# One increment per group of products, made by a drain, and two PSUM banks for spread gates

**Profiler page.** How to read it: one execution, slowest core, us unless ns; L and a number is a source line. 1 busy time by engine, 2 the same in 40 slices (tenths; PEclk the granted TensorE clock), 3 DMA queues, 4 the chain that set the end, 5 groups by cost and what they waited for, 6 DMA issues and landing times.

```text
span 7219.9 us, 67440 instructions
## 1 busy us (share of the span) xinstructions
PE 3959.1 (55%) x19408; PEld 1330.3 (18%) x19408; DVE 4184.1 (58%) x4795; ACT 2866.7 (40%) x3766; POOL 3630.1 (50%) x3444
## 2 busy tenths in 40 slices
PE   0011110499999999999999991000000002888988
PEld 0011110133333333333333330000000000222222
DVE  8999999555555555555555557941111013666666
ACT  0010001577777777777777771100000001544444
POOL 3000000000007777777777778877777775644451
PEclk9965555699999999999999995555555555987788
DMA  1000000011112222222222223321211112322222
GB/s 51 0 0 0 0 0 22 21 30 30 30 30 41 48 44 49 44 49 38 50 44 46 44 49 112 124 60 37 44 26 42 34 36 44 71 60 59 51 68 53
DMA packets 287256, 303.47 MB, mean 42 GB/s; under 512 B 178301, under 2 KB 242024, under 8 KB 286184
## 3 DMA queue, kind: packets, MB, share of 16 engines
q1 hardware_dynamic: 145848, 226.51, 10.3%
q0 software_dynamic: 107840, 72.05, 7.4%
q10 hardware_dynamic: 33280, 1.18, 0.3%
HBM read 139.76 MB, written 140.87 MB: 39 GB/s over the span
## 4 chain that ended last, share of the span: by engine, by line
POOL 40%; PE 16%; issue 14%; DVE 5%; DMA 3%; ACT 3%; DVEq 0%; SPq 0%; ACTq 0%; POOLq 0%
POOL rows L1080 39%; PE acc L1209 4%; PE up L1301 3%; DMA rows<-htab_d,cidx 3%; PE eacc L1289 3%; PE gram L1228 2%; PE gram L1229 2%; PE gb L1309 2%; DVE hg L1823 1%; ACT hid L1464 1%; ACT L1464 1%; ACT rel L1396 0%; PE misc L1156 0%; DVE res L1813 0%; PE misc L1183 0%
## 5 line engine op out<-in xcount | busy, mean ns | idle before, releaser
L1080 POOL DMA_INDIRECT rows<-htab_d,cidx x2624 | 2947.2, 1123 | 837.6 <-issue 771.6
L1584 DVE TENSOR_TENSOR s<-rel 128x1024 f32<-128x1024 f32 (+1 forms) x960 | 1071.6, 1118 | 1336.3 <-ACT rel L1396 1331.3
L1396 ACT ACTIVATE rel<-gram 128x1024 f32<-128x1024 f32 (+1 forms) x1440 | 1343.9, 940 | 727.1 <-PE gram L1229 684.9
L1209 PE MATMUL acc<-s,gT 128*64 128x512 f32 (+1 forms) x5760 | 1435.2, 577 | 0.0
L1228 PE MATMUL gram<-hl 128*128 128x512 f16 (+1 forms) x2880 | 1034.7, 365 | 89.8 <-ACT rel L1396 51.1
L1229 PE MATMUL gram<-hl,lh 128*128 128x512 f16 (+1 forms) x2880 | 1020.7, 360 | 0.0
L1265 PE MATMUL tailsT<-ident,tails 128*20 128x128 f32 x24 | 4.8, 392 | 1642.5 <-DVE tails L1710 1642.5
L241 PE MATMUL turned<-ident,edges 128*128 128x128 f32 x544 | 100.3, 366 | 1006.6 <-DVEq L358 1006.6
L1433 ACT ACTIVATE FX<-X 128x656 f32<-128x656 f32 x32 | 24.0, 749 | 1569.3 <-DVE X L1680 1569.3
L1133 POOL DMA_INDIRECT R<-seg_d,nidx x576 | 549.0, 953 | 191.9 <-issue 165.5
L1045 POOL MEMSET mean<- 64x64 f32 x1 | 0.1, 144 | 1272.6 <-POOLq L90 1272.6
(11 more groups left out here) (330 smaller groups left out, 4687.6 us busy)
## 6 DMA issues: line engine op xcount, KB each, us to landing
rows<-htab_d,cidx POOLq DMA_INDIRECT x2624
raw_d<-rows POOLq DMA_DIRECT2D x32, 984.0 KB
got<-raw_d SPq DMA_DIRECT2D x32, 984.0 KB, 5.3
seg_d<-got SPq DMA_DIRECT2D x32, 984.0 KB, 3.9
lh<-hl SPq DMA_DIRECT2D x64, 288.0 KB, 4.1
x_d<-x SPq DMA_DIRECT2D x32, 576.0 KB, 3.1
tn_d<-tf SPq DMA_DIRECT2D x32, 576.0 KB, 2.8
tne<-tn_d SPq DMA_DIRECT2D x32, 576.0 KB
```

The costliest lines, as they stand in the source:

```text
L1080: pool.indirect_dma_start(out=rows[:, c % 2, j, :], out_offset=None, in_=n.htab, in_offset=bass.IndirectOffsetOnAxis(ap=cidx[:, c % 2, j:j ...
L1209: last = pe.matmul(acc[(par + c) % 2][j * C:(j + 1) * C, 0:w], gT[:, par, 2 * k + j, :], s2[:, u % SLOTS, j * w:(j + 1) * w], start=k == 0 ...
L1396: act.activation(rel[:, t % RELS, 0:2 * w].rearrange("p (j x) -> p j x", j=2), gram[(par + t) % 2][:, :, 0:w], ACT.Relu, scale=1.0 / SPLIT ...
L1584: dve.tensor_tensor(s2[:, t % SLOTS, 0:2 * w], rel[:, t % RELS, 0:2 * w], rel[:, t % RELS, 0:2 * w], ALU.mult).then_inc(v_s2, 1)
```

**Old kernel.**

| what | value |
|---|---|
| median of 3 runs | 7209.12 us |
| the profiled execution's own time, and its span | 7221.74 us, 7219.9 us |
| TensorE products busy in the span | 3959.1 us (55%) |
| VectorE, ScalarE, GpSimd busy | 4184.1, 2866.7, 3630.1 us |
| gathers of edge rows (L1080), 2624 of them | 2947.2 us busy, 837.6 us idle just before them |
| share of these gathers in the chain that ended last | 39% |
| 1700 to 4900 us (images): TensorE products busy, granted clock | 2546.22 of 3200 us, 0.91 |
| 4900 to 5900 us (gathers alone): TensorE products busy | 0.00 us |
| 6300 to 7200 us (experts): TensorE products busy, granted clock | 789.29 of 900 us, 0.83 |

**Task.**

```python
# x: (32, 64, 48, 48); per image xf is 64 x 2304
xn = xf / norm(xf, over channels)
s = relu(xn.T @ xn) ** 2                     # 2304 x 2304 for each image
x = x + (Wc @ xf + bc) @ s.T                 # "images" stage, on the channel-normed x
t = layernorm(tokens of x)                   # 73728 tokens of 64 numbers
# graph attention over 262144 edges and a loop for every token:
h = t @ W_gat; e = leaky_relu(a_src[src] + a_dst[dst])
agg = segment_softmax_sum(h[src], e, dst)    # gathers, one per edge
g = softmax of the top 2 of 4 mean head scores of layernorm(agg)
t = t + sum over 4 experts of g[e] * (gelu(t @ W1[e] + b1[e]) @ W2[e] + b2[e])
```

**Modification.** In the images, the increments of the Gram, `pre`, `turn`, `post` and `tokens` groups leave their last product and go to a `pe.drain()` behind it. The values (`acc`) no longer increment at every step, but by a drain after the last of the 9 steps of a chunk; the waits of ScalarE and VectorE on the slots of `s2` go, since the increment of a later Gram group already follows those products. In the experts, the `gb` increment goes, `down` increments once in 4 steps, and one drain for each step, after `gb` and `up`, makes the increment `pe_up`. `gb` gets two banks and `up` one; `gb` is now made ahead of `up`, `hg` has three buffers in place of two, and `down` runs two steps behind in place of one.

```diff
         hid = ph("hid", [HID, 2, 2, EW])
-        hg = ph("hg", [HID, 2, 2, EW])
+        hg = ph("hg", [HID, 3, 2, EW])
         res = ph("res", [P, 2, HALF])
-        up = [late.enter_context(nc.psum_tensor(f"up{i}", [P, 2, 512], F32)) for i in range(2)]
-        gb = late.enter_context(nc.psum_tensor("gb", [P, 2, 512], F32))
+        up = late.enter_context(nc.psum_tensor("up", [P, 2, 512], F32))
+        gb = [late.enter_context(nc.psum_tensor(f"gb{i}", [P, 2, 512], F32)) for i in range(2)]
         eacc = [late.enter_context(nc.psum_tensor(f"eacc{i}", [P, 512], F32)) for i in range(2)]
...
         a_hid = sem("a_hid")
-        pe_gb = sem("pe_gb")
         v_hg = sem("v_hg")
...
                         rows = slice(h * C, (h + 1) * C)
-                        last = pe.matmul(misc[:, h, (s - s0) * P:(s - s0 + 1) * P], xh[rows, par, s * P:(s + 1) * P], wpre[rows, :],
+                        pe.matmul(misc[:, h, (s - s0) * P:(s - s0 + 1) * P], xh[rows, par, s * P:(s + 1) * P], wpre[rows, :],
                                          start=True, stop=True)
-                last.then_inc(pe_pre, 1)
+                pe.drain().then_inc(pe_pre, 1)
 
...
                 for q in range(q0, q0 + k):
-                    last = pe.transpose(bank[:, (q - q0) * P:(q - q0 + 1) * P], tw[:, q, :, :].rearrange("p a c -> p (a c)"), ident16[:, :])
-                last.then_inc(pe_tr, 1)
+                    pe.transpose(bank[:, (q - q0) * P:(q - q0 + 1) * P], tw[:, q, :, :].rearrange("p a c -> p (a c)"), ident16[:, :])
+                pe.drain().then_inc(pe_tr, 1)
 
...
                         rows = slice(h * C, (h + 1) * C)
-                        last = pe.matmul(misc[:, h, (s - s0) * PW:(s - s0 + 1) * PW], x2[rows, par, s * P:(s + 1) * P], wpost[rows, :],
+                        pe.matmul(misc[:, h, (s - s0) * PW:(s - s0 + 1) * PW], x2[rows, par, s * P:(s + 1) * P], wpost[rows, :],
                                          start=True, stop=True)
-                last.then_inc(pe_post, 1)
+                pe.drain().then_inc(pe_post, 1)
 
...
                 for s in range(s0, s0 + k):
-                    last = pe.transpose(misc[:, i % 2, (s - s0) * P:(s - s0 + 1) * P], t2[:, s, :, :].rearrange("p a c -> p (a c)"), n.ident[:, :])
-                last.then_inc(pe_tt, 1)
+                    pe.transpose(misc[:, i % 2, (s - s0) * P:(s - s0 + 1) * P], t2[:, s, :, :].rearrange("p a c -> p (a c)"), n.ident[:, :])
+                pe.drain().then_inc(pe_tt, 1)
 
...
                 for j in (0, 1):
-                    last = pe.matmul(acc[(par + c) % 2][j * C:(j + 1) * C, 0:w], gT[:, par, 2 * k + j, :], s2[:, u % SLOTS, j * w:(j + 1) * w],
+                    pe.matmul(acc[(par + c) % 2][j * C:(j + 1) * C, 0:w], gT[:, par, 2 * k + j, :], s2[:, u % SLOTS, j * w:(j + 1) * w],
                                      start=k == 0, stop=k == PAIRS - 1)
-                last.then_inc(pe_acc, 1)
+                if k == PAIRS - 1:
+                    pe.drain().then_inc(pe_acc, 1)
 
...
                         pe.matmul(bank[:, j, 0:w], hl[:, par, pixels], hl[:, par, o:o + w], start=True, stop=False)
-                        last = pe.matmul(bank[:, j, 0:w], lh[:, par, pixels], hl[:, par, o:o + w], start=False, stop=True)
-                    last.then_inc(pe_gram, 1)
+                        pe.matmul(bank[:, j, 0:w], lh[:, par, pixels], hl[:, par, o:o + w], start=False, stop=True)
+                    pe.drain().then_inc(pe_gram, 1)
                     if t >= LAG:
...
                 for h in (0, 1):
-                    last = pe.matmul(bank[h * C:(h + 1) * C, 0:EW], w2[:, k, :], hg[:, (i + 0) % 2, h, :], start=False, stop=k == NX - 1)
-                last.then_inc(pe_dn, 1)
+                    pe.matmul(bank[h * C:(h + 1) * C, 0:EW], w2[:, k, :], hg[:, i % 3, h, :], start=False, stop=k == NX - 1)
+                if k == NX - 1:
+                    pe.drain().then_inc(pe_dn, 1)
 
...
                         pe.wait_ge(tx_in[par], 32 * (nth + 1))
+                    if i == 0:
+                        pe.wait_ge(gl_in[par], 96 * (nth + 1))
                     if before or i >= 2:
-                        pe.wait_ge(a_hid, b * ESTEPS + i - 1)
+                        pe.wait_ge(v_hg, b * ESTEPS + i - 1)
+                    for h in (0, 1):
+                        o = h * HALF + cp * EW
+                        pe.matmul(gb[i % 2][:, h, 0:EW], pick[:, k, :], g[0:2 * NX, par, o:o + EW], start=True, stop=True)
+                    if before or i >= 1:
+                        pe.wait_ge(a_hid, b * ESTEPS + i)
                     for h in (0, 1):
                         rows_ = slice(h * C, (h + 1) * C)
-                        last = pe.matmul(up[i % 2][:, h, 0:EW], w1[rows_, k, :], tne[rows_, par, cp * EW:(cp + 1) * EW], start=True, stop=True)
-                    last.then_inc(pe_up, 1)
-                    if i == 0:
-                        pe.wait_ge(gl_in[par], 96 * (nth + 1))
-                    if before or i >= 1:
-                        pe.wait_ge(v_hg, b * ESTEPS + i)
-                    for h in (0, 1):
-                        o = h * HALF + cp * EW
-                        last = pe.matmul(gb[:, h, 0:EW], pick[:, k, :], g[0:2 * NX, par, o:o + EW], start=True, stop=True)
-                    last.then_inc(pe_gb, 1)
-                    if i:
-                        down(b, par, i - 1, not before)
+                        pe.matmul(up[:, h, 0:EW], w1[rows_, k, :], tne[rows_, par, cp * EW:(cp + 1) * EW], start=True, stop=True)
+                    pe.drain().then_inc(pe_up, 1)
+                    if i >= 2:
+                        down(b, par, i - 2, not before)
                     elif before:
-                        down(b - 1, 1 - par, ESTEPS - 1, False)
+                        down(b - 1, 1 - par, ESTEPS - 2 + i, False)
             mix(pe, combine)
-            down(B - 1, 1, ESTEPS - 1, False)
+            for i in (ESTEPS - 2, ESTEPS - 1):
+                down(B - 1, 1, i, False)
 
...
                         act.wait_ge(a_rel, STEPS * b + t + 1)
-                        at_least(act, pe_acc, STEPS * b + t - SLOTS + 1)
                         act.activation(s2[:, t % SLOTS, 0:2 * w], rel[:, t % RELS, 0:2 * w], ACT.Square).then_inc(a_s2, 1)
...
                         act.wait_ge(v_hg, b * ESTEPS + i - 1)
-                    act.activation(hid[:, i % 2, :, :], up[i % 2][:, :, 0:EW], ACT.Gelu, bias=b1t[:, i % NX:i % NX + 1]).then_inc(a_hid, 1)
+                    act.activation(hid[:, i % 2, :, :], up[:, :, 0:EW], ACT.Gelu, bias=b1t[:, i % NX:i % NX + 1]).then_inc(a_hid, 1)
                     if ahead >= 1:
...
 
-                dve.wait_ge(pe_acc, STEPS * b + PAIRS * (c + 1))
+                dve.wait_ge(pe_acc, NCH * b + c + 1)
                 if c == 0:
...
                         dve.wait_ge(a_rel, STEPS * b + t + 1)
-                        at_least(dve, pe_acc, STEPS * b + t - SLOTS + 1)
                         dve.tensor_tensor(s2[:, t % SLOTS, 0:2 * w], rel[:, t % RELS, 0:2 * w], rel[:, t % RELS, 0:2 * w], ALU.mult).then_inc(v_s2, 1)
...
 
-                dve.wait_ge(pe_dn, b * ESTEPS + (cp + 1) * NX)
+                dve.wait_ge(pe_dn, b * ECH + cp + 1)
                 if cp == 0 and (not isinstance(nth, int) or nth):
...
                     dve.wait_ge(a_hid, b * ESTEPS + i + 1)
-                    dve.wait_ge(pe_gb, b * ESTEPS + i + 1)
-                    if before or i >= 2:
-                        dve.wait_ge(pe_dn, b * ESTEPS + i - 1)
-                    dve.tensor_tensor(hg[:, i % 2, :, :], gb[:, :, 0:EW], hid[:, i % 2, :, :], ALU.mult).then_inc(v_hg, 1)
-                    if before and i == 1:
+                    dve.tensor_tensor(hg[:, i % 3, :, :], gb[i % 2][:, :, 0:EW], hid[:, i % 2, :, :], ALU.mult).then_inc(v_hg, 1)
+                    if before and i == 2:
                         sums(b - 1, 1 - par, nth - 1 + par, ECH - 1)
-                    if i % NX == 1 and i > 1:
+                    if i % NX == 2 and i > 2:
                         sums(b, par, nth, i // NX - 1)
...
                         gate_part(b + 1, 1 - par, nth + par, NEXT_AT[i])

```

More of the change, by code:

```diff
@@ L1259, in _ @@
             pe.wait_ge(ew_in, 160)
-            pe.transpose(up[0][0:HID, 0, 0:NX], b1r[:, :], n.ident[0:NX, 0:NX]).then_inc(pe_b, 1)
+            pe.transpose(up[0:HID, 0, 0:NX], b1r[:, :], n.ident[0:NX, 0:NX]).then_inc(pe_b, 1)
             pe.wait_ge(v_set, 1)
@@ L1609, in _ @@
             dve.wait_ge(pe_b, 1)
-            dve.tensor_copy(b1t[:, :], up[0][0:HID, 0, 0:NX]).then_inc(v_set, 1)
+            dve.tensor_copy(b1t[:, :], up[0:HID, 0, 0:NX]).then_inc(v_set, 1)
             done = [1]
```

**Effect.** Slower: a run takes 0.92% more time than it did.

The changed kernel takes 7269.89 us (median of 10 runs, 7261.3 to 7313.13) where the kernel before, run beside it, takes 7212.95 us: a ratio of 1.0092, with a 95% interval of 1.0064 to 1.0119. It is slower by about 57 us. The profiled spans are 7251.0 us and, before, 7219.9 us, only 31.1 us apart: the profiled execution of the kernel before, 7221.74 us, was slower than its median, and that of the changed kernel, 7252.81 us, was faster.

What follows compares the result with a forecast made beforehand. The prediction took TensorE to bound both stages, with only the first images on the path. Images 15 us and experts 85 us made 100 us less, slightly discounted: 7120 us, range 7000 to 7260 us.

Steps and rivals of the forecast that it cites:

- the size of the drain: Images: a drain costs some 0.1 to 0.15 us more than the increment's 0.10 us, leaving about 0.04 us less per step.
- the saving of the increment: Images: most of the 0.16 us behind the values goes with their increment; experts: increments that go give some 65 us.
- only the first images count: Images: of 32 only some 7, or 330 steps, come before the gathers start and count; about 15 us less.
- the sign: Experts: faster, with 120 + 65 - 40 - 60 = 85 us less.
- Two terms: Experts: most of TensorE's 120 us of waiting for `hg` goes; late gelus with one `up` bank return perhaps 60 us.
- a discount: Experts: a little taken off the 100 us less, since at a mean granted clock of 0.83 TensorE waits less.
- The strongest other side: Images and experts: each drain costs 0.3 us, 330 and 384 steps add some 200 us, near 7290 us; slower, chance 0.20.

**Why the prediction was wrong.**

I forecast 7120 us (7000 to 7260) and a faster kernel. It takes 7269.89 us against 7212.95 us, 57 us or 0.9% more: the way up to the experts became 112 us longer in the profiled executions, and the experts gave back some 55 us.

**The main cause is the drain in the images.** It holds the next product back: the values start 0.68 us after the last Gram product, which the profile gives 0.38 us, where they started after 0.31 us. And in the images TensorE is the bound: before the change its products were busy for 2493.67 of the 2600 us from 1700 to 4300 us. With the increments of the images put back on the products and nothing else changed, the kernel took 7148.4 us, 121 us less than the changed kernel's 7269.89 us, and the gathers started at 2157 us as before the change, not at 2318 us. With one drain that increments nothing added to the kernel before, the Gram stage grew from 2965 to 3417 us, 0.31 us a drain, and the kernel took 7301.26 us: so it is the stop of TensorE and not a later increment. A second drain behind the first cost 0.08 us, so most of the price falls only where a product stands right ahead of the drain. Before the change the Gram products start 0.21 us apart though the profile gives each 0.38 us (its end is modelled), and the values start 0.07 us ahead of the end of the last one (2172.43 to 2172.74 us). Across the drain that increments nothing there is no such overlap: the values start 0.20 and 0.30 us behind that end (2481.60 to 2482.18 and 2484.77 to 2485.45 us).

**The step that failed first: the size of the drain, and its number.** I forecast that an image step would take 0.04 us less: a drain 0.10 to 0.15 us dearer than the increment it replaced, against 0.16 us saved behind the values. A drain measured 0.31 to 0.32 us more. What a drain costs has no row in a trace without one, and I should have left room for that. The sum also had one drain for each step and put the others (behind the values of a chunk, `pre`, `turn`, `post` and `tokens`) at nothing: with the Gram drains alone the gathers started 117.6 us later, with all of them 160.6 us later. In place of 15 us less, the way to the gathers became 160.6 us longer.

**The step that failed second: the saving of the increment.** I read the 0.16 us between the values' four passes and the next Gram product as the price of the increment, since a pair of products without one showed no gap. With 8 of 9 of these increments gone, and no drain, the products still stand 1.01 us apart, and the Gram stage takes 2961.9 us, not 2964.9 us; with the images untouched it took 2961.3 us in another run, so nothing was saved. The gap stands between that pair of products, whose weights and types differ, with or without an increment, and the pair that I compared it with was another one. In the experts I took 65 us for the increments that go, which the gaps I named do not even give (two of 0.10 to 0.15 us in 384 steps are 77 to 115 us). It was nothing there too: where TensorE waits for nothing, a step takes 2.07 us at full clock with all increments and with most of them gone. Whether the 0.10 us ahead of the values belongs to the Gram increment was not tested; no run took that increment away without a drain. Two adjacent groups that differ in several things do not price one of them.

**That only the first images count was right, their number a little low.** I took some 7 images, or 330 steps, ahead of the first gather; 378 steps had started when it did (756 starts of the first Gram product's line, two in a step), 8.4 images. The Gram stage grew by 642 us, the gathers started 160.6 us later, and the rest of that ran beside the gathers. A part even came back: between 2400 and 4200 us GpSimd issued 1305 gathers where it had issued 1246, and all 2624 took 50.9 us less. That the gathers come closer together beside slower images was not foreseen, and it isn't fully explained: with the drain that increments nothing there were 1274 in that window, but all 2624 took 3823.8 us, as before the change. With two such drains there were 1287, and all took 3793.0 us.

**In the experts the sign was right, and the size in part by luck.** I forecast 85 us less. The profiled run had 81 us less, but the medians say some 55 us: with the increments of the images back on the products, and its gathers starting as before, the kernel took 7148.4 us, beside 7203.48 us for the kernel before. At full clock an image takes 31.22 us, where it took 31.33 us, which is 3.5 us in 32 images. Two terms had about their size: TensorE's waits for `hg` went (113.4 to 17.6 us over 900 us), and waits for the gelu with the one `up` bank came (50.1 us). The increments gave nothing, and the drains, for which I had 40 us, took 0.7 us an image, 22 us. The gain is nearly all clock, which the forecast had only as a discount: the granted clock over 900 us rose from 0.81 to 0.94. Part of that step is chance, since the same experts' code showed 0.81, 0.86 and 0.88 in three profiled kernels. In the kernel before, TensorE waited up to 1.8 us for `hg`, and each of the 22 falls of the clock to half over these 900 us came within 2.1 us of the end of a wait of at least 1.38 us. The timeline of TensorE in the kernel before shows one, and the windows around it the granted clock (third from the right):

```profile
6699.46 0.92 PE L1301 MATMUL up<-tne,w 64*128 64x384 f32 x4
6701.97 0.49 PE L1309 MATMUL gb<-ge,pick 8*128 8x384 f16 x2 [1.59 <-DVE hg L1823]
6702.40 0.87 PE L1289 MATMUL eacc<-hg,w 128*64 128x384 f32 x4
6703.19 1.04 PE L1301 MATMUL up<-tne,w 64*128 64x384 f32 x4
6704.16 0.82 PE L1309 MATMUL gb<-ge,pick 8*128 8x384 f16 x2
6704.91 1.55 PE L1289 MATMUL eacc<-hg,w 128*64 128x384 f32 x4
```
```profile
6696.00:6701.90 5.90, 3.26 (x16) 0.91 (x14) 5.32 (x12) 2.36 (x3) 4.38 (x6) 1.00 0.36 72
...
6704.00:6712.00 8.00, 8.00 (x24) 2.04 (x22) 3.73 (x9) 2.08 (x3) 3.70 (x4) 0.50 0.46 138
```

The granted clock goes from 1.00 to 0.50, and the same product takes 1.55 us where it took 0.87 us. In the changed kernel the longest wait of TensorE over the same 900 us is 1.2 us, and the clock falls 7 times, where it fell 22 times. Not every wait is followed by a fall: before the change 22 of 49 waits of 1.2 us or more are, and in the changed kernel 6 of the 27 waits of 1.2 us. That the waits bring the falls about is my reading, and no run shows it.

**What the experts' drains do is half settled.** Without them, and with the new order and banks (`gb` ahead of `up`, `down` two steps behind), the kernel took 7181.83 us without the images' drains, 33 us more than with the experts' drains (7159.22 to 7210.72 against 7141.81 to 7157.02). With the images' drains it took 7280.67 us, 11 us more, which the spread of the runs covers. The granted clock was 0.86 and 0.87, not 0.94. In the old order a drain behind `up` gave 7219.85 us, 1.0025 of the kernel before (1.0003 to 1.0048), at 0.85. Each alone is within the 0.81 to 0.88 of the old experts; only the two together showed 0.94, in two kernels. What the new order gives alone needs no clock: an image takes 30.54 us at full clock in place of 31.33 us, 25 us in 32 images, and the kernel without any drain is 22 us below the kernel before. Why the clock is higher with both was not shown.

**The strongest other side was half right.** It said that a drain costs 0.3 us and names 7290 us. The price was right, and the steps ahead of the gathers paid it; the experts did not, where a drain showed 0.15 to 0.29 us and in part lay in waits. Its reason, that a drain stops the loading ahead of weights, does not show in the traces: the values' weights start to load with their first product in the kernel before too (both at 2172.74 us), and with the drain 0.03 us ahead of it (2485.42 and 2485.45 us). I had the number and gave it too small a chance, 0.20.

**What to carry to other kernels.**

Where TensorE is the bound, put the increment on the last product of a group and not on a drain: products that start 0.21 us apart, though the profile gives each 0.38 us, lost about 0.3 us at each drain here, and the kernel with the increments back on the products of the images, at 7148.4 us, was the fastest of all. To price an increment, take it away and measure, rather than compare the gaps of two different pairs of products. And where a stage shows stretches at half clock, compare it at full clock first, and profile the same code more than once: here the clock gave nearly all of a stage's gain, and it also differed by 0.07 between executions of the same code.

**What the runs showed that was not expected.**

- A drain on TensorE costs 0.31 us on average behind the Gram products (f16, mostly 512 columns), 0.15 to 0.29 us behind `up`, and 0.08 us behind another drain.
- Removing 1280 increments from TensorE's products changed a stage of 2965 us by 3 us, no more than two kernels with the same images differ. In the experts the products start at the same distances with and without them.
- Gathers by GpSimd came closer together where TensorE's stage beside them ran slower: 1305 against 1246 in 1800 us, with 1274 and 1287 at stages of 3417 and 3538 us.
- The same experts ran faster with a drain in every step (1044.0 us at a granted clock of 0.94) than without (1070.6 us at 0.86), in one profiled execution of each and by 33 us in the medians, though at full clock an image takes 0.7 us longer with it.
- The same experts, with edits in the images alone, showed a granted clock of 0.81, 0.88 and 0.86 in three profiled kernels.
